# A six-slot ring for the scan's states, shared row tiles, and delta in the exponential's tile

## The edit

The ring `h` gets six slots, and the scan of a step waits for the product six steps before it. The ring of products `hc` stays at four (`CRING`), and so do the decays and the distance of TensorE's sum (`YLAG`). To make room, the small row tiles `dt_rows`, `b16` and `dt_fold` become partition ranges of one tile `rows`, with the weight load in two parts; the absolute value goes to `low` instead of `ex`, and `delta` is written into `ex`. So the exponential of a later unit, which writes `ex`, waits until the delta there has been multiplied by u and stored.

```diff
--- before.py
+++ after.py
@@ -21,7 +21,8 @@
 MM = 512
 EPS = 1e-5
 A_LOG_MAX = 80.0
-HRING = 4
+HRING = 6
+CRING = 4
 ARING = 4
 YLAG = 4
 B_AT, DUT_AT = 6, 7
@@ -58,18 +59,18 @@
 
         ident = sb("ident", [P, P])
         sel = sb("sel", [P, QD])
-        dt_rows = sb("dt_rows", [RK, CH])
-        dt_fold = sb("dt_fold", [2 * RK, MM])
-        dtw = sb("dtw", [2 * RK, 2 * P])
+        rows = sb("rows", [64 + 2 * RK, CH])
+        dt_rows = rows[0:RK, :]
+        b16 = rows[32:32 + NS, :]
+        dt_fold = rows[64:64 + 2 * RK, 0:MM]
+        dtw = sb("dtw", [64 + 2 * RK, 2 * P])
         dtb = sb("dtb", [P, 2])
-        b16 = sb("b16", [NS, CH])
         rates = [sb(f"rates{i}", [P, STEPS]) for i in range(2)]
         xu = sb("xu", [P, PACK])
         rl = sb("rl", [P, PACK])
         ex = sb("ex", [P, PACK])
         lnx = sb("lnx", [P, PACK])
         low = sb("low", [P, PACK])
-        delta = sb("delta", [P, PACK])
         one = sb("one", [P, 1])
         ln1 = sb("ln1", [P, 1])
         duT = [sb(f"duT{i}", [P, NBLK, DG, QN, QD]) for i in range(2)]
@@ -80,7 +81,7 @@
         drep = [[sb(f"drep{i}_{g}", [P, CH]) for g in range(DG)] for i in range(2)]
         dA = sb("dA", [P, ARING, CH])
         h = sb("h", [P, HRING, CH])
-        hc = sb("hc", [P, HRING, CH])
+        hc = sb("hc", [P, CRING, CH])
         ysb = sb("ysb", [P, DG, MM])
         yfwd = sb("yfwd", [P, DG, MM])
         carry = sb("carry", [P, (NCH + 1) * STEPS])
@@ -142,7 +143,9 @@
                     sp.dma_start(dt_rows[:, :], rows[:, ds(t0, CH)]).then_inc(dt_loaded, 16)
                     for k in range(2):
                         sp.dma_start(dt_fold[k * RK:(k + 1) * RK, :], rows[:, ds(t0 + k * MM, MM)]).then_inc(dt_loaded, 16)
-                    sp.dma_start(dtw[:, :], dram["dtw"][ds(od, 1)].rearrange("a r n -> (a r) n")).then_inc(dt_loaded, 16)
+                    wts = dram["dtw"][ds(od, 1)].rearrange("a r n -> (a r) n")
+                    sp.dma_start(dtw[0:RK, 0:P], wts[0:RK, 0:P]).then_inc(dt_loaded, 16)
+                    sp.dma_start(dtw[64:64 + 2 * RK, P:2 * P], wts[:, P:2 * P]).then_inc(dt_loaded, 16)
                     sp.dma_start(dtb[:, :], dram["dtb"][ds(od, 1)].rearrange("a p n -> (a p) n")).then_inc(dt_loaded, 16)
 
                 def load_xc(r, t0):
@@ -172,9 +175,9 @@
 
                 def store_delta(i):
                     rows = dram["delta"][i]
-                    sp.dma_start(rows[0:P, :], delta[:, 0:CH]).then_inc(delta_stored, 16)
+                    sp.dma_start(rows[0:P, :], ex[:, 0:CH]).then_inc(delta_stored, 16)
                     for k in range(2):
-                        sp.dma_start(rows[P:D, k * MM:(k + 1) * MM], delta[k * 64:(k + 1) * 64, CH:PACK]).then_inc(delta_stored, 16)
+                        sp.dma_start(rows[P:D, k * MM:(k + 1) * MM], ex[k * 64:(k + 1) * 64, CH:PACK]).then_inc(delta_stored, 16)
 
                 def load_drep(g, i):
                     for n in range(QN):
@@ -229,7 +232,7 @@
                     load_dt(*third)
                     sp.wait_ge(y_evacuated, U * 3 + 3)
                     store_y(*before)
-                    sp.wait_ge(prod_done, U * STEPS + (QSTEPS + YLAG))
+                    sp.wait_ge(prod_done, U * STEPS + (QSTEPS + HRING))
                     load_quarter(2, *now)
                     if d:
                         sp.wait_ge(y_stored, U * 32 + 48)
@@ -241,13 +244,13 @@
                     sp.wait_ge(aux_drained, U * 8 + (AUX0 + 5))
                     load_xc(second[0], second[2])
                     load_b16(second[1], second[2])
-                    sp.wait_ge(prod_done, U * STEPS + (2 * QSTEPS + YLAG))
+                    sp.wait_ge(prod_done, U * STEPS + (2 * QSTEPS + HRING))
                     load_quarter(3, *now)
                     sp.wait_ge(prep_step, U * 4 + (PREP0 + 3))
                     store_delta(i)
-                    sp.wait_ge(prod_done, U * STEPS + (3 * QSTEPS + YLAG))
+                    sp.wait_ge(prod_done, U * STEPS + (3 * QSTEPS + HRING))
                     load_quarter(0, q, t0)
-                    sp.wait_ge(prod_done, U * STEPS + (4 * QSTEPS + YLAG))
+                    sp.wait_ge(prod_done, U * STEPS + (4 * QSTEPS + HRING))
                     load_quarter(1, q, t0)
 
                 with sp.Fori(0, B) as b:
@@ -282,7 +285,7 @@
                 sp.wait_ge(y_evacuated, NU * 3 + 3)
                 store_y(4 * B, 0)
                 sp.wait_ge(y_stored, 32 * (NU + 1) + 16)
-                sp.wait_ge(dt_loaded, 80 * (NU + 3))
+                sp.wait_ge(dt_loaded, 96 * (NU + 3))
                 sp.wait_ge(xc_loaded, 48 * (NU + 2))
                 sp.wait_ge(b16_loaded, 16 * (NU + 2))
                 sp.wait_ge(rates_loaded, 16 * (NU + 1))
@@ -308,9 +311,9 @@
                 def add_y(s, i):
 
                     _, pair, g = place(i)
-                    pe.wait_ge(prod_done, s + (1 + YLAG))
+                    pe.wait_ge(prod_done, s + (1 + HRING))
                     for k in range(2):
-                        last = pe.matmul(ps_y[k * QD:(k + 1) * QD, g, :], sel[:, :], hc[:, i % HRING, k * MM:(k + 1) * MM],
+                        last = pe.matmul(ps_y[k * QD:(k + 1) * QD, g, :], sel[:, :], hc[:, i % CRING, k * MM:(k + 1) * MM],
                                          start=(pair == 0), stop=(pair == 2 * QUARTERS - 1), skip_group_check=True)
                     last.then_inc(ysum_done, 1)
 
@@ -324,12 +327,12 @@
                     if k < 2:
                         last = pe.matmul(ps_x[:, :], dtw[0:RK, 0:P], dt_rows[:, k * MM:(k + 1) * MM], start=True, stop=True)
                     else:
-                        last = pe.matmul(ps_x[:, :], dtw[:, P:2 * P], dt_fold[:, :], start=True, stop=True)
+                        last = pe.matmul(ps_x[:, :], dtw[64:64 + 2 * RK, P:2 * P], dt_fold[:, :], start=True, stop=True)
                     last.then_inc(aux_filled, 1)
 
                 def turn_b():
                     for blk in range(NBLK):
-                        last = pe.transpose(ps_x[:, blk * NS:(blk + 1) * NS], b16[:, blk * P:(blk + 1) * P], ident[0:NS, 0:NS])
+                        last = pe.transpose(ps_x[:, blk * NS:(blk + 1) * NS], b16[:, blk * P:(blk + 1) * P], ident[32:32 + NS, 32:32 + NS])
                     last.then_inc(aux_filled, 1)
 
                 def turn_du(j):
@@ -346,9 +349,9 @@
                 pe.wait_ge(cleared, 3)
                 for g in range(DG):
                     for k in range(2):
-                        last = pe.matmul(ps_y[k * QD:(k + 1) * QD, g, :], sel[:, :], hc[:, HRING - 1, 0:MM], start=True, stop=True)
+                        last = pe.matmul(ps_y[k * QD:(k + 1) * QD, g, :], sel[:, :], hc[:, CRING - 1, 0:MM], start=True, stop=True)
                     last.then_inc(ysum_done, 1)
-                pe.wait_ge(dt_loaded, 80)
+                pe.wait_ge(dt_loaded, 96)
                 for k in range(3):
                     if k > 0:
                         pe.wait_ge(aux_drained, k)
@@ -363,7 +366,7 @@
                 for i in range(2):
                     fill_b(i, i, 0, 1)
                 for W in (1, 2):
-                    pe.wait_ge(dt_loaded, 80 * (W + 1))
+                    pe.wait_ge(dt_loaded, 96 * (W + 1))
                     for k in range(3):
                         pe.wait_ge(aux_drained, 5 + 3 * W + k)
                         step_product(k)
@@ -396,7 +399,7 @@
                         if i in X_AT:
                             k = X_AT.index(i)
                             if k == 0:
-                                pe.wait_ge(dt_loaded, U * 80 + 320)
+                                pe.wait_ge(dt_loaded, U * 96 + 384)
                             pe.wait_ge(aux_drained, U * 8 + (AUX0 + 5 + k))
                             step_product(k)
 
@@ -423,13 +426,16 @@
                     part = slice(k * MM, (k + 1) * MM)
                     act.wait_ge(aux_filled, at + k + 1)
                     act.activation(rl[:, part], ps_x[:, :], ACT.Relu, bias=dtb[:, k // 2:k // 2 + 1])
-                    act.activation(ex[:, part], ps_x[:, :], ACT.Abs, bias=dtb[:, k // 2:k // 2 + 1]).then_inc(aux_drained, 1)
-
-                def soft_step(k, at, W):
+                    act.activation(low[:, part], ps_x[:, :], ACT.Abs, bias=dtb[:, k // 2:k // 2 + 1]).then_inc(aux_drained, 1)
+
+                def soft_step(k, at, W, freed=None):
                     done = W * 5
                     if k == 0:
                         act.wait_ge(aux_drained, at + 3)
-                        act.activation(ex[:, :], ex[:, :], ACT.Exp, scale=-1.0).then_inc(soft_act, 1)
+                        if freed is not None:
+                            act.wait_ge(prep_step, freed[0])
+                            act.wait_ge(delta_stored, freed[1])
+                        act.activation(ex[:, :], low[:, :], ACT.Exp, scale=-1.0).then_inc(soft_act, 1)
                     elif k == 1:
```

(22 more changed lines are left out.)

## The program it belongs to

```python
dt, Bmat, Cmat = jnp.split(x_dbl, [R, R + N], axis=2)          # R = 6, N = 16
delta = softplus(einsum('bkrl,kdr->bkdl', dt, dtproj_w) + dtproj_b)
A = -jnp.exp(A_logs)
def step(h, t):
    u_t, d_t, b_t, c_t = t
    h = jnp.exp(d_t[..., None] * A) * h + (d_t * u_t)[..., None] * b_t[:, :, None, :]
    return (h, einsum('bkdn,bkn->bkd', h, c_t))
_, ys = jax.lax.scan(step, h0, (xs, delta, Bmat, Cmat))        # over L positions
```

## Where the time went without the edit

| quantity | us |
|---|---|
| median of three runs | 9671.5 (9667.2 to 9677.83) |
| profiled execution, its own time | 9654.61 |
| its span in the profile | 9653.1 |
| VectorE busy | 7952.5 (82%) |
| TensorE busy | 7564.1 (78%) |
| ScalarE busy | 6141.2 (64%) |
| GpSimd busy | 6033.1 (62%) |
| store of `delta` (512 KB), from issue to landing | 7.3 |
| load of rows of B / C (256 KB), from issue to landing | 6.1 / 5.0 |

### Its profile

The page is one execution under the profiler, slowest core; times in us unless marked ns, Lnnn a source line. Parts: engine busy times, 40 slices in busy tenths (PEclk is TensorE's granted clock), DMA queues, the critical chain, the costliest instruction groups (busy, mean ns, idle before and its releaser), DMA issues. The chain is left out here.

```text
span 9653.1 us, 121305 instructions
## 1 busy us (share of the span) xinstructions
PE 7564.1 (78%) x32268; PEld 3413.4 (35%) x32268; DVE 7952.5 (82%) x6373; ACT 6141.2 (64%) x10208; POOL 6033.1 (62%) x3246
## 2 busy tenths in 40 slices
PE   8996688788887888888888866589678887777777
PEld 2332344344443444444344432133234443222322
DVE  8896699999999999999999965576479998886555
ACT  2222788888888888888888863211288988112545
POOL 2222799999999999999999960000189999000000
PEclk9998899999999999999999987699889999887777
DMA  1323466565556656556556665301246666210000
GB/s 50 87 66 88 104 156 152 137 159 146 147 147 151 151 138 162 140 140 159 145 146 150 154 165 144 100 24 35 59 123 149 151 153 154 64 46 18 14 15 18
DMA packets 389630, 1087.46 MB, mean 113 GB/s; under 512 B 92696, under 2 KB 95412, under 8 KB 384514
## 3 DMA queue, kind: packets, MB, share of 16 engines
q1 hardware_dynamic: 379652, 1019.76, 42.4%
q0 software_dynamic: 6880, 52.35, 2.1%
q10 hardware_dynamic: 2688, 11.02, 0.4%
HBM read 857.33 MB, written 225.53 MB: 112 GB/s over the span
## 5 line engine op out<-in xcount | busy, mean ns | idle before, releaser
L617 POOL TENSOR_TENSOR scan_hc<-scan_h,scan_crep 128x1024 f32<-128x1024 f32 x1920 | 4513.0, 2374 | 81.7 <-PE scan_ps_y L313 65.2
L562 DVE TENSOR_TENSOR_SCAN scan_h<-scan_dA,scan_carry,scan_ps_b 128x1024 f32<-128x1024 f32 x1536 | 3535.9, 2336 | 341.4 <-PE scan_ps_b L305 94.6
L419 ACT ACTIVATE scan_dA<-scan_drep,scan_rates 128x1024 f32<-128x1024 f32 x1928 | 2206.6, 1145 | 728.6 <-DVE scan_h L562 719.8
L313 PE MATMUL scan_ps_y<-scan_hc,scan_sel 128*64 128x512 f32 x7712 | 2092.2, 621 | 2.5 <-POOL scan_hc L617 2.5
L460 ACT ACTIVATE scan_outer<-scan_duT,scan_bT 128x192 f32<-128x192 f32 x5168 | 1971.2, 442 | 0.1
L305 PE MATMUL scan_ps_b<-scan_ident,scan_duT 128*128 128x128 f32 x7696 | 1058.2, 281 | 764.3 <-DVE scan_h L562 764.3
L305 PEld LDWEIGHTS scan_ps_b<-scan_ident,scan_duT 128*128 128x128 f32 x7696 | 836.5, 142 | 1396.4 <-DVE scan_h L562 1350.2
L305 PE MATMUL scan_ps_b<-scan_ident,scan_outer 128*128 128x128 f32 x7696 | 1064.4, 282 | 242.7 <-DVE scan_h L562 145.4
L554 DVE TENSOR_TENSOR scan_ps_b<-scan_ps_b,scan_brep 128x1024 f32<-128x1024 f32 x960 | 1159.9, 1208 | 29.6 <-PE scan_ps_b L305 24.4
L305 PEld LDWEIGHTS scan_ps_b<-scan_ident,scan_outer 128*128 128x128 f32 x7696 | 835.1, 142 | 956.4 <-DVE scan_h L562 543.3
L562 DVE TENSOR_TENSOR_SCAN scan_h<-scan_dA,scan_ps_b 128x1024 f32<-128x1024 f32 x384 | 861.1, 2276 | 127.9 <-PE scan_ps_b L305 92.0
(11 more groups left out here) (210 smaller groups left out, 8319.4 us busy)
## 6 DMA issues: line engine op xcount, KB each, us to landing
scan_crep<-scratch_c SPq DMA_DIRECT2D x1296, 256.0 KB, 5.0
scan_brep<-scratch_b SPq DMA_DIRECT2D x648, 256.0 KB, 6.1
scan_drep<-scratch_delta SPq DMA_DIRECT2D x492, 256.0 KB, 8.5
scratch_y<-scan_ysb SPq DMA_DIRECT2D x164, 384.0 KB, 4.5
scan_xu<-scratch_xc SPq DMA_DIRECT2D x84, 512.0 KB, 7.3
scratch_delta<-scan_delta SPq DMA_DIRECT2D x84, 512.0 KB, 7.3
scan_yfwd<-scratch_y SPq DMA_DIRECT2D x80, 384.0 KB, 7.8
scan_xu<-scratch_xc SPq DMA_DIRECT2D x168, 128.0 KB, 8.8
```

What stands on the lines that cost most here:

```text
L313: last = pe.matmul(ps_y[k * QD:(k + 1) * QD, g, :], sel[:, :], hc[:, i % HRING, k * MM:(k + 1) * MM], start=(pair == 0), stop=(pair == 2 * ...
L419: act.activation(dA[:, i % ARING, :], drep[parity][g][:, :], ACT.Exp, scale=rates[parity][:, col:col + 1]).then_inc(exp_done, 1)
L562: dve.tensor_tensor_scan(h[:, i % HRING, step], dA[:, i % ARING, step], ps_b[:, i % 2, step], start, ALU.mult, ALU.add).then_inc(scan_done, 1)
L617: pool.tensor_tensor(hc[:, i % HRING, :], h[:, i % HRING, :], crep[slot][:, :], ALU.mult).then_inc(prod_done, 1)
```

## On the chip

The kernel now needs 0.53% less time.

| | before | after |
|---|---|---|
| median, us (4 runs each) | 9674.67 (9667.2 to 9682.49) | 9617.84 (9604.9 to 9622.57) |
| profiled span, us | 9653.1 | 9614.9 |
| first scan stage, first to last scan, us | 4704.2 | 4664.2 |
| second scan stage, us | 1174.5 | 1167.6 |
| GpSimd idle from 1500 to 5500 us | 101.5 | 71.9 |

The ratio is 0.9947, with a 95% interval from 0.9934 to 0.9959. The kernel is faster by 57 us, about half of what was forecast. In the profiles the two scan stages are 40.0 + 6.9 = 46.9 us shorter. The profiled spans differ by only 38.2 us, since this execution of the kernel after spent 8.7 us more outside the scan stages, where nothing was changed.

The account below looks back on a forecast made before the run. The prediction took GpSimd to set the pace in the scan stages, with VectorE close behind. Its terms, the ring's gain and ScalarE's new wait, gave 9671.5 - 120 + 15 = 9566 us, range 9510 to 9630 us.

Parts of the forecast that it names:

- What bounds the kernel: Scan stages: GpSimd sets the pace, VectorE close behind; products take 2372 ns each, scans 2345 ns.
- How much of GpSimd's idle time would go: Scan stages, 5879 us: GpSimd idles 2.5%, 149 us; four fifths of it, 120 us, was counted as saved.
- the ring's gain: Scan stages: two more state slots give VectorE 4.7 us more lead, covering one 3.50 us GpSimd preparation; saves 120 us.
- ScalarE's new wait before each stage: Before each scan stage, ScalarE's third exponential waits until delta is stored: about 7 us a stage, 15 us for both.
- The way to a slower time: ScalarE's exponential waits for GpSimd's last preparation, 1 us late in 80 units, no gain: 9767 us; slower, chance 0.05.
- The fifth kept back: Scan stages: a fifth of 149 us stays, as TensorE meets products four steps after their scans and product ring stays four.

## Looking back

### Why the prediction was half right

**What bounds the kernel: right.** The prediction said that GpSimd sets the pace in the scan stages, with VectorE close behind, and that the four-slot ring stops VectorE during GpSimd's preparation and makes GpSimd wait later. With six slots VectorE's wait for GpSimd fell from 60.2 to 2.5 us in a stretch of 4000 us. With the ring alone put back to four slots and everything else of the change kept, the kernel took 9664.13 us against 9665.75 before (ratio 1.0002, 0.9992 to 1.0011), so without the ring nothing is gained.

**How much of GpSimd's idle time would go: this step failed.** The prediction put GpSimd's idle time at 149 us over the scan stages, counted four fifths of it, 120 us, as the ring's gain, and kept back a fifth for TensorE's order of work and the unchanged ring of products. In fact idle time fell from 101.5 to 71.9 us in those 4000 us, three tenths; over 5879 us of scan stages that is 29.6 / 4000 x 5879 = 44 us, near the 46.9 us that the two stages became shorter. The reason is neither of the two that were named. **The main cause is that the replicated rows of B were issued behind those of C in SyncE's queue**: a VectorE that runs further ahead reaches its next multiplication before they land, and its wait for them grew from 0.5 to 47.7 us. It gives up there the lead that the larger ring allows, and GpSimd then waits for scans (46.5 us). With the order of these loads exchanged in the changed kernel, and nothing else that brought their issue forward, that wait vanished, GpSimd idled for 14.9 us, and the kernel took 9545.8 us against 9667.98 before: a gain of 122 us, which is about the term that had been forecast for the ring. The ring has its part in that gain: with four slots, loading B's rows early and spreading TensorE's addition of forward sums brought the kernel only to 9632.89 us, 33 us below the one before.

That 9617.84 us still lies in the predicted range of 9510 to 9630 us is luck: nothing in the prediction foresaw this wait, and the 15 us that it charged in vain (below) hide a part of the 63 us by which the ring's term was too large.

The rows for this were at hand: the loads of B take 6.1 us from issue to landing, start only after GpSimd's product of the old quarter unit, and stand behind four loads of C, and VectorE already waited for them twice, 0.5 us in all. The prediction asked whether the ring's slots cover a preparation, and not what else VectorE needs by the time it arrives earlier.

In the Trainium skill, the page "DMA: Bandwidth & Descriptors", section "Two DMAs through the same engine are not ordered", says that within one queue of one DMA engine descriptors start in order but are pipelined. The runs agree as far as they go: issued ahead of C's rows, B's took a median of 4.2 us to land instead of 6.0, and C's 5.7 instead of 4.9.

**ScalarE's new wait before each stage, 15 us: wrong, it costs nothing that shows.** The prediction charged 7 us a stage for the third exponential's wait until delta has been stored. These rows show the start of the first scan stage (SPq is SyncE's queue), the first of them from the kernel before, the others from the kernel after:

```profile
1029.79 0.69 ACT L425 ACTIVATE scan_rl<-scan_ps_x,scan_dtb 128x512 f32<-128x512 f32 x1 [14.89 <-PE scan_ps_x L325]
...
1020.96 0.34 SPq L178 DMA_DIRECT2D scratch_delta<-scan_ex  x1
1021.34 1.25 SPq L180 DMA_DIRECT2D scratch_delta<-scan_ex  x2
...
1028.49 0.69 ACT L428 ACTIVATE scan_rl<-scan_ps_x,scan_dtb 128x512 f32<-128x512 f32 x1 [15.21 <-PE scan_ps_x L328]
...
1036.64 1.48 ACT L438 ACTIVATE scan_ex<-scan_low 128x1536 f32<-128x1536 f32 x1
```

The exponential at 1036.64 shows no wait of its own. ScalarE had already stood for 15.21 us until TensorE's product of the next rows, and those were loaded behind the same store; in the kernel before, that idle time was 14.89 us. The second stage shows the same: no wait at the exponential, and 15.81 us against 14.88 before it. The new wait lies in the shadow of an old one.

**The way to a slower time: the wait appeared, and GpSimd did not feel it.** The prediction's worst case was that ScalarE's exponential waits for GpSimd's last preparation in every unit, so that the next decays come 1 us late in each of 80 units. It does wait, 6.1 us in 4000 after the change:

```profile
ACT scan_ex L438 <- POOL scan_xu L596: 6.1, 11, 1.1
```

With B's rows loaded as soon as their buffer is free, where VectorE's lead is kept, it waits 52.5 us in 4000, which is 0.9 us a unit and so about the delay that was feared. But VectorE then waited 4.7 us for decays, against 10.3 before the change, GpSimd waited 2.2 us for scans, and that kernel took 9533.56 us: with four decays made ahead, the delay hardly reaches VectorE.

**TensorE: its price is open, but small.** The fifth kept back stood for TensorE meeting a product four steps after its scan, and for the four slots of the product ring. Both were the same in all runs, so their cost alone isn't shown. With B's rows loaded as soon as their buffer is free, GpSimd idled for 14.0 us in 4000, 11.8 of them until a sum on TensorE; over 5879 us the 14.0 are 21 us, which bounds what removing that idle time could give. Spreading TensorE's block of forward sums over three steps in that kernel changed nothing (9533.32 against 9533.56 us), but it didn't shorten VectorE's waits for TensorE either. Why TensorE stops at those places wasn't tried.

### What to carry to other kernels

A deeper ring moves the leading engine ahead in time, and every other input of that engine then has to be there earlier by as much: before counting the gain, list its inputs and compare each one's landing with the new arrival, above all those whose load waits for the engine that lags. In a queue that issues in program order, as SyncE's did in these timelines, put the loads for the leading engine ahead of those for the lagging one. A new wait that ends before an older one beside it costs nothing, so look for the older one before charging the new.

### What the runs showed that was not expected

A GpSimd record can become longer without GpSimd becoming slower. With B's rows ahead of C's the median product lasted 2458 ns instead of 2372 before the change, yet the starts of two pairs lie 4.77 us apart, as they did before (4.76 us). The first two lines are from the timeline before, the three below from that of the kernel with B's rows first (x2 stands for two products in one line):

```profile
4006.90 4.73 POOL L617 TENSOR_TENSOR scan_hc<-scan_h,scan_crep 128x1024 f32<-128x1024 f32 x2
...
4011.66 4.74 POOL L617 TENSOR_TENSOR scan_hc<-scan_h,scan_crep 128x1024 f32<-128x1024 f32 x2
```

```profile
3080.25 4.82 POOL L623 TENSOR_TENSOR scan_hc<-scan_h,scan_crep 128x1024 f32<-128x1024 f32 x2
3084.88 0.32 POOL L617 COPY scan_carry<-scan_h 128x2 f32 x1
3085.02 4.83 POOL L623 TENSOR_TENSOR scan_hc<-scan_h,scan_crep 128x1024 f32<-128x1024 f32 x2
```

The pair that begins at 3080.25 ends by its record at 3085.07, after the copy that follows it began (3084.88) and after the next pair began (3085.02). The records overlap, and not only here: between 1500 and 5500 us GpSimd's records in that kernel add up to 4225 us, more than the 4000 us that passed, and 1348 products began instead of 1316 before the change. So the pace of an engine is read from the distance of starts, not from the mean duration. Why the records grew longer stays open.
